# Converting half slices between the first convolution columns, and sending two relays of the third wave together, in a one-core recurrent-and-attention block

## What was changed

Four places are edited. ACT no longer converts slices 2 and 3 ahead of the first convolution columns; it converts them in halves of 256 columns after columns 0, 2, 3 and 4, and `out_hi` moves from columns 3 and 4 to columns 5 and 7. POOL makes the low parts of slices 2 and 3 one column later, and three of them, not two, behind `s_dt`; step 5 of the statistics of sequence 1 moves on DVE to behind `BF1`. SP sends queries and keys of the third wave (a == 2) out together before it fetches either back, and writes `RH` and `RL` of sequence 0 together after the second wave. `load_slice(3)` is asked for ahead of the FFN's first down weights.

```diff
@@ helpers
+        def split_hi_part(act, c, half):
+            cols = slice(512 * c + 256 * half, 512 * c + 256 * half + 256)
+            act.wait_ge(s_hw[c], 16)
+            act.copy(WH[:, :, cols], W0[c][:, :, 256 * half:256 * half + 256]).then_inc(s_wh[c], 1)
+
         def split_lo_part(pool, c, m):
             cols = slice(512 * c + 128 * m, 512 * c + 128 * m + 128)
-            pool.wait_ge(s_wh[c], 1)
+            pool.wait_ge(s_wh[c], m // 2 + 1)
@@ fast_scalar
-            split_hi(act, 2)
-            split_hi(act, 3)
             conv_open(0, 0)
             conv_open(0, 1)
             for d in range(8):
                 conv_close(0, d)
                 if d + 2 < 8:
                     conv_open(0, d + 2)
+
+                if d in (0, 2):
+                    split_hi_part(act, 2, d // 2)
                 if d in (3, 4):
-                    out_hi(2 * d - 2, 2)
+                    split_hi_part(act, 3, d - 3)
+                if d in (5, 7):
+                    out_hi(d - 1, 2)
@@ fast_vector
                 if b == 0:
-                    for step in range(2, 6):
+                    for step in range(2, 5):
                         fast_deviations(dve, 1, step)
@@
                                   DTB[:, :, :].unsqueeze(2).to_broadcast([128, 4, 7, NS]), ALU.mult).then_inc(s_f, 1)
+                if b == 0:
+                    fast_deviations(dve, 1, 5)
                 dve.wait_ge(s_f, f + 6)
@@ fast_pool
             for d in range(7):
                 conv_low(pool, 0, d)
-                if d < 6:
-                    split_lo_part(pool, 2 + d // 4, d % 4)
+                if 1 <= d < 6:
+                    split_lo_part(pool, 2 + (d - 1) // 4, (d - 1) % 4)
@@
                     pool.wait_ge(s_dt, 7)
-                    split_lo_part(pool, 3, 2)
-                    split_lo_part(pool, 3, 3)
+                    for m in range(1, 4):
+                        split_lo_part(pool, 3, m)
                     fast_powers(pool, 1)
@@ relay is cut in two: relay_out ends before, relay_back begins at
+        def relay_back(sp, w, n):
+            r = w % 4
             if w == 1 and n == 0:
@@ attn_sync
-                    relay(sp, a, how)
-
-                    if a < 2 and how == 1:
-                        turned_out(sp, 0, (a,))
+                    if a == 2:
+
+                        relay_out(sp, a, how)
+                        if how == 1:
+                            relay_back(sp, a, 0)
+                            relay_back(sp, a, 1)
+                    else:
+                        relay_out(sp, a, how)
+                        relay_back(sp, a, how)
+                    if a == how == 1:
+                        turned_out(sp, 0)
@@ ffn_sync
             load_slice(sp, 2)
+            load_slice(sp, 3)
 
             sp.wait_ge(a_wt, 3 * HEADS - 36)
             sp.wait_ge(a_qo[1], 128 * NB)
             for n in range(EARLY):
                 sp.dma_start(DST[:, n, :], wd_[n]).then_inc(m_wd, 16)
-            load_slice(sp, 3)
```

More of the change, by code:

```diff
@@ L1613, in prep_pool, with turned_out, relay_out @@
             pool.wait_ge(a_fl, 1)
-        def turned_out(sp, b, halves=(0, 1)):
+        def turned_out(sp, b):
             sp.wait_ge(a_rl, 4 * b + 4)
-            for half in halves:
+            for half in range(2):
                 sp.dma_start(f32((rh_d, rl_d)[half][b]), f32((RH, RL)[half][:, :, :])).then_inc(a_rst, 16)
-        def relay(sp, w, n):
+        def relay_out(sp, w, n):
             r, u = w % 4, w % 2
```

## The computation

```python
xn = _layernorm(x)
s = _L0_attn_ref(xn, ...)      # state-space branch, per sequence:
#   xz = xn @ W_in.T                        (512 -> 2 x 1024; x half and gate half)
#   x_conv = silu(causal 4-tap conv of the x half)
#   p = x_conv @ W_x.T                      (B, C and dt)
#   h = exp(A dt) h + dt B x_conv;  y = C.h + D x_conv
#   out = (y * silu(z)) @ out_W.T
g = _silu(_L0_ffn_ref(xn, ...)) # per sequence:
#   attention with 16 heads of 32; mod = 0.1 tanh(attn @ A)
#   gate = silu(h @ W_in_base.T + mod (h @ A) @ B);  up = h @ W_up_base.T
#   residual + (gate * up) @ W_down.T
return x + s * g
```

## Where the time went without the edit

| what | value |
|---|---|
| median of three executions | 2544.13 us |
| profiled execution, its own time | 2548.15 us |
| span of its records | 2546.1 us |
| PE busy | 2479.6 us, 97% of the span |
| DVE / ACT / POOL busy | 54% / 42% / 19% |
| share of the chain that ended last | PE 87%, DVE 5%, ACT 2%, DMA 2%, SP queue 1% |
| PE busy from 20 to 54 us | 29.06 of 34.00 us, granted clock 0.95 |
| PE busy from 826 to 900 us | 66.84 of 74.00 us, granted clock 0.98; DMA share 0.76 |
| PE busy from 900 to 1440 us | 522.99 of 540.00 us |
| waits of PE from 1480 to 1800 us | 0.2 us in all |

### Its profile

How to read it: one execution, slowest core, us unless ns; L and a number is a source line. 1 busy time by engine, 2 the same in 40 slices (tenths; PEclk the granted TensorE clock), 3 DMA queues, 4 the chain that set the end, 5 groups by cost and what they waited for, 6 DMA issues and landing times.

```text
span 2546.1 us, 38404 instructions
## 1 busy us (share of the span) xinstructions
PE 2479.6 (97%) x14359; PEld 1996.8 (78%) x14359; DVE 1368.0 (54%) x2860; ACT 1062.2 (42%) x1765; POOL 472.8 (19%) x430
## 2 busy tenths in 40 slices
PE   7999999999999999999999899999999999999998
PEld 5878878878778677777777678888888788888887
DVE  6856667667655588888888851221214322222323
ACT  6444544544544477777777731111112211111111
POOL 4000000000001254444443600000000202222222
PEclk9999999999999999999999999999999999999999
DMA  4000000100003776666666311111113312222212
GB/s 142 18 34 1 34 25 9 34 17 17 17 17 106 214 205 196 192 187 186 177 165 184 119 65 44 50 50 50 50 50 124 124 46 95 100 95 99 96 67 83
DMA packets 106971, 228.12 MB, mean 90 GB/s; under 512 B 14976, under 2 KB 15488, under 8 KB 100624
## 3 DMA queue, kind: packets, MB, share of 16 engines
q1 hardware_dynamic: 105056, 225.31, 27.8%
q10 hardware_dynamic: 1728, 0.29, 0.1%
HBM read 149.77 MB, written 75.50 MB: 88 GB/s over the span
## 4 chain that ended last, share of the span: by engine, by line
PE 87%; DVE 5%; issue 2%; ACT 2%; DMA 2%; SPq 1%; POOL 0%; DVEq 0%; ACTq 0%
PE PS L72 14%; PE PS L74 13%; PE PS L73 13%; PE PS L2207 4%; PE PS L2208 4%; PE PS L2209 4%; PE PS L1710 3%; PE PS L1729 3%; PE PS L1687 2%; PE PS L806 2%; PE PS L807 2%; PE PS L808 2%; PE PS L1689 2%; PE PS L1688 2%; PE PS L792 1%
## 5 line engine op out<-in xcount | busy, mean ns | idle before, releaser
L2276 DVE TENSOR_TENSOR SG<-SG,PS 128x512 f32<-128x512 f32 x124 | 85.3, 688 | 642.8 <-PE PS L74 640.9
L74 PE MATMUL PS<-FH,GU 128*128 128x512 f32 x992 | 388.3, 391 | 0.0
L72 PE MATMUL PS<-FH,GU 128*128 128x512 f32 x992 | 387.4, 390 | 0.2 <-DVE DW L2267 0.2
L73 PE MATMUL PS<-FL,GU 128*128 128x512 f32 x992 | 387.5, 391 | 0.0
L1895 DVE CUSTOM_DVE_ANT_0 PS<-PS,MK 128x512 f32<-128x512 f32 (+3 forms) x512 | 243.5, 504 | 91.4 <-PE PS L1710 90.4
L2246 ACT ACTIVATE SG<-PS 128x512 f32<-128x512 f32 x124 | 74.4, 600 | 467.3 <-PE PS L2183 467.3
L2312 POOL TENSOR_SCALAR XN<-XT,MEAN,RSTD 128x512 f32<-128x512 f32 x32 | 69.5, 2170 | 942.6 <-DMA M<-m_scratch 942.6
L1831 ACT ACTIVATE PF<-PS 128x512 f32<-128x512 f32 (+1 forms) x384 | 200.1, 526 | 83.9 <-PE PS L1731 82.0
L2249 ACT CAST GH<-SG 128x512 fp32r<-128x512 f32 x124 | 76.9, 620 | 348.2 <-DVE SG L2276 348.2
L72 PEld LDWEIGHTS PS<-FH,GU 128*128 128x128 f32 x992 | 186.4, 188 | 41.2 <-ACT SG L2246 0.6
L73 PEld LDWEIGHTS PS<-FL,GU 128*128 128x128 f32 x992 | 186.5, 188 | 41.0
(11 more groups left out here) (299 smaller groups left out, 5327.3 us busy)
## 6 DMA issues: line engine op xcount, KB each, us to landing
qk_scratch<-QT SPq DMA_DIRECT2D x128, 256.0 KB, 4.7
QS<-qk_scratch SPq DMA_DIRECT2D x96, 256.0 KB, 4.0
KS<-qk_scratch SPq DMA_DIRECT2D x96, 256.0 KB, 4.0
FH<-rh_scratch SPq DMA_DIRECT2D x16, 1024.0 KB, 5.5
FL<-rl_scratch SPq DMA_DIRECT2D x16, 1024.0 KB, 7.5
XF<-in_x_dram SPq DMA_DIRECT2D x32, 256.0 KB, 4.1
s_scratch<-ZS SPq DMA_DIRECT2D x8, 1024.0 KB, 4.3
rh_scratch<-RH SPq DMA_DIRECT2D x8, 1024.0 KB, 10.6
```

The costliest lines, as they stand in the source:

```text
L72: pe.matmul(o, lh(k), xh(k), start=open_ and k == 0, stop=False, skip_group_check=True)
L73: pe.matmul(o, lh(k), xl(k), start=False, stop=False, skip_group_check=True)
L74: last = pe.matmul(o, ll(k), xh(k), start=False, stop=close and k == nk - 1, skip_group_check=True)
```

## A guess before measuring

The prediction took PE, busy for 97% of the span, as the bound. Terms of minus 3.9, 1.3, 2.5 and 0 us sum to minus 7.7 us; with 0.7 us taken off, it forecast 2537.1 us, range 2533.0 to 2541.5 us.

## On the chip

About level: a run takes 0.26% less time than it did.

| | before | after |
|---|---|---|
| median of 14 runs each | 2543.31 us (2542.03 to 2546.8) | 2536.66 us (2534.04 to 2541.38) |
| ratio, 95% interval | | 0.9974 [0.9966, 0.9982] |
| span of the profiled execution | 2546.1 us | 2534.2 us |

The change made the kernel faster by 6.65 us on the medians. The spans of the two profiled executions lie 11.9 us apart. The profiled execution of before took 2548.15 us, above all 14 timed runs, so not all of that difference belongs to the change.

The account below looks back on a forecast made before the run.

Parts of the forecast that it names:

- PE's wait for the first rows product: Start of the kernel: PE's 3.2 us pause shrinks by about 2.6 us, plus 1.3 us from PE's clock; minus 3.9 us.
- 1.3 us from PE's clock: 20 to 54 us, granted clock 0.95: a short pause in place of the long one gives back 1.3 us more.
- the forecast wait of 0.6 us: Wait left ahead of the first rows product, as DVE's own set-up holds it until about 25.2 us.
- ACT's late *opening* of column 0: Ahead of the first Silu: two slice conversions, 3.71 us, delay the opening to 26.87 us; opened at once, 23.25 us.
- Step 5 of the statistics moved back: Ahead of the decays on DVE: moving step 5 back takes out PE's 1.3 us wait; minus 1.3 us.
- The third wave's keys: Third wave's relay: keys sent with the queries come about 5 us earlier, removing PE's 2.33 us wait; minus 2.5 us.
- 2 MB of stores: Contrary case: RH and RL, written ahead of third wave's stores, delay its keys some 7 us; with half slices' cost, 2551 us.
- The FFN's loads: Order of the FFN's loads: it lies under no wait; 0 us.
- The 0.7 us that the prediction took off for later waits: Deduction from the summed gain of 7.7 us: 0.7 us for gains that a later wait on DVE eats.

## Review

### Why the prediction was right in sum, and where a step of it missed

The main cause of the gain lies in the first 50 us: ScalarE (ACT) no longer converts two slices of weights, 3.7 us of work, ahead of the first Silu. With the changes of the first 70 us alone (this one, GpSimd's low parts in their new order, and step 5 of the statistics moved back) the kernel took 0.9978 [0.9969, 0.9987] of the time before, against 0.9974 [0.9966, 0.9982] for the whole. The prediction said 2537.1 us, from 2544.13 us; 2536.66 us was measured, and the range of 2533.0 to 2541.5 us held it.

**PE's wait for the first rows product, forecast minus 3.9 us.** This was to be 2.6 us less waiting and 1.3 us from PE's clock. The end of the first columns is ACT's copy of PFM, the finished rows products. In the four profiles with the deferred half slices it comes at 48.58 to 49.92 us, in the four without at 51.63 to 54.03 us; the means, 49.05 and 52.97 us, lie 3.9 us apart. The first rows product comes 2.8 us earlier on the same means, and the forecast wait of 0.6 us is 0.66 us in the trace of the changed kernel. From the first rows product to the copy of PFM took 20.40 us before (32.80 to 53.20) and 18.99 us after (29.92 to 48.91), 1.4 us less, and the granted clock of the stretch from 20 to 54 us rose from 0.95 to 1.00. Before, the matmuls that followed PE's 3.2 us of idleness stood about 0.43 us apart and later ones 0.23 us, which fits a step from 1.2 to 2.4 GHz. The Trainium skill's page "TensorE: Matmul & The Clock Gate", section "What's actually happening", names these two levels, and the trace agrees.

The 1.3 us for the clock hold only where the clock falls. In a kernel with the old start, where only the order of the sync engine's transfers was changed, PE waited 3.6 us for the same product, longer than in any other profile, and the granted clock stayed at 1.00: from the rows product to the copy of PFM it took 19.00 us, as in the changed kernel. In the other three profiles with the old start the clock fell and the stretch took 20.35 to 20.61 us. So the pause alone does not settle it, and what does was not found; how many of the timed executions before paid these 1.4 us is not known.

The link that the prediction named in this step was only one of two. It said that the chain waited for ACT's late *opening* of column 0. In the kernel before that link did end last, but by 0.41 us: VectorE's taps were done at 29.99 us, and ACT, with 3.71 us of conversions, 1.44 us of openings and a table load of 1.28 us behind it, was free at 29.60 us. Opened first, with both conversions still whole behind it, the Silu came 0.39 us earlier, PE still waited 2.8 us, and the time did not fall: 1.0004 [0.9995, 1.0013]. The taps then finished at 26.78 us, but ACT came to the Silu only at 29.63 us. What counts is when ScalarE is free for the Silu. Both places lie ahead of the Silu on one in-order engine, and moving work from one to the other gains next to nothing. In the changed kernel VectorE's taps are the limit: the table load runs while VectorE computes them, and ACT then waits 0.94 us for the taps. The Trainium skill's page "ScalarE: Activation LUTs", section "What ACT_TABLE_LOAD costs", gives 1283 ns for the load and a drain of about 1380 ns besides. The load agrees; of the drain nothing is seen in the kernel with the columns opened first, since the Silu starts 0.01 us behind the load's end (28.34 + 1.28 against 29.63 us), and the load starts within 0.02 us of the conversions' end.

**Step 5 of the statistics moved back, forecast minus 1.3 us.** This term was mis-sized by a factor of two: the stretch from the copy of PFM to ACT's copy of CBT (end of the statistics and decays of sequence 0) is 14.06 us instead of 14.70 us, minus 0.64 us, and among kernels with the same code there it repeats within 0.05 us. The prediction took PE's whole wait for CK, the first product of the decays, as removable. In the trace of after VectorE, no longer held by GpSimd's power, waits 0.70 us for PE's decays, which PE issues only behind its next gate column; PE's wait for CK is 0.4 us, not zero, and 0.3 us of waiting for RC, an operand that GpSimd makes, came new. The prediction also left out that the change gives GpSimd one more low part ahead of that power. In one profile with step 5 left in its old place and the rest changed, the stretch took 16.53 us. So the move is not a side gain: without it this stretch lost 1.8 us against the kernel before. About 1.0 us of that is VectorE's longer wait for the power (2.14 us instead of 1.12 us), and some 0.6 us comes behind PE's pause of 2.3 us, where the granted clock was 0.68 and the copy of CBT waited for PE's transposes.

**The third wave's keys, forecast minus 2.5 us.** The mechanism was right: keys that lay ready were waiting for the queries' round trip through DRAM. From the last store of s_scratch, the result of the state-space branch, to the third fetch of keys took 47.1 to 47.9 us in the five profiles with one relay after the other and 42.4 to 43.5 us in the three with the grouped one, 4.6 us less on the means where about 5 us were forecast. PE could take the keys up 52.5 to 53.7 us behind that store in the five, and 50.9 and 50.7 us behind it in the two grouped ones that still waited: fetched right behind the queries, they land later behind their fetch. PE's wait for these keys was 1.0 to 3.8 us in the five and between 0 and 0.8 us in the three, 2.3 and 0.5 us on the means, and the fourth fetch came 2.1 us sooner. The slow matmuls behind the pause went too: from 879 to 882 us the granted clock was 0.50 before and 1.00 after. With the grouping taken out and the two stores of 1 MB still moved together, the wait was 3.8 us. The prediction feared that 2 MB of stores would delay these keys by some 7 us. They lengthened the queries' way to DRAM by 4 to 5 us, about as much as the two single stores of before cost in two places (2 us each), and the keys came no later than in a kernel with the old stores (53.7 us behind s_scratch in both). The grouping without the moved stores was not run. In whole times the part is small: the moved stores and the grouping alone gave 0.9992 [0.9983, 1.0001], which no change would also fit.

**The FFN's loads, forecast 0 us.** Alone they gave 1.0001 [0.9992, 1.0010].

**The sum.** The stretches of the traces give 3.9 and 0.64 us, and PE's wait for the third wave's keys fell by 1.8 us on the means; 6.65 us was measured and 7.0 us forecast. The 0.7 us that the prediction took off for later waits had no row behind it. It is about what the step 5 term was too large by, so that the total came so close is partly luck. The parts timed alone multiply to 0.9971 (0.9978 x 0.9992 x 1.0001) against 0.9974 for all, which is no difference within their intervals. The pair of profiles shows another 3.6 us between the fourth wave's keys and the FFN (586.50 and 582.86 us). That is scatter: in all eight profiles the stretch took 582.5 to 586.8 us, 586.77 us in a kernel with the changed start and 582.51 us in one with the old relays. Which of its waits varies was not settled.

### What to carry to other kernels

When an engine is late with the first operation of a chain, ask when it is free for the last one that it does there: moving foreign work from ahead of the first to between the two gained 0.4 us at the Silu here and nothing in the whole, moving it behind the last gained 2.8 us at the rows product. Work that is deferred pushes something else back, so look at what waits behind it in its new place, as DVE's statistics did here for GpSimd's power. Two round trips through DRAM whose data are both ready went faster here in one group; a large store just ahead of them lengthened the first. A term that stands on PE's clock is best given as a range from nothing to its full size when it rests on one profile.

### What the runs showed of the hardware

- In the first four waves the store of a wave's queries needed 4.5 to 5.4 us from its issue to the fetch that waits for it without another store ahead (after the first wave, where it was 2.7 us), 7.1 to 7.3 us behind one store of 1 MB, and 9.5 to 10.2 us behind two.
- In the first 50 us executions of equal code differ by over 2 us: PFM was copied at 51.63, 53.20 and 54.03 us in three kernels that are the same up to there. About 1.4 us of it is PE's clock behind the wait for the first rows product: it stayed at 1.00 in the first of the three, behind a wait of 3.6 us, and fell in the other two (to 0.56 and 0.69 from 32 to 35 us) behind waits of 3.2 and 3.3 us. The stretch from there to the copy of CBT then repeats within 0.05 us.
- The granted clock also fell to its lower level behind waits of 1.7 to 3.8 us for the third wave's keys in four kernels, and behind one of 2.3 us near 64 us in the kernel without the moved step 5. Behind the keys' waits of 0.8 to 1.0 us it stayed at 1.00.
- ScalarE stands idle for about 3.3 us and VectorE for 4.7 to 6.0 us where each enters the program's branch near 20 us; for VectorE the profile names no releaser. For ScalarE it names none before and PE's first products after, though the pause is the same. The Trainium skill's page "Runtime: NRT & Kernel Launch", section "Instruction fetch mechanics", says that a taken branch out of the fetched window stalls for a fetch; no run here tells whether that is the cause.
